# The hand-written order of the passage and the routing in an RWKV and mixture-of-experts kernel, rearranged at nine places

## The chip, the cores and the metric

The kernel runs on one core of a Trainium2 chip. The metric is the device time of one execution in microseconds (us), the median of three runs. The engines are TensorE (PE, matrix products and transposes), VectorE (DVE), ScalarE (ACT), GpSimd (POOL) and SyncE (SP, which only issues transfers). Each runs its own list of instructions strictly in the order in which it is written; semaphores tie the lists together.

## The reference

Input x has 4 sequences of 1024 rows with 512 channels in float32. The block computed is

```
x = x + layernorm(attention(layernorm(x)))     # RWKV linear attention
x = x + layernorm(ffn(layernorm(x)))           # shared expert + routed experts
attention: k, v, r = mixed(x) @ Wk, Wv, Wr
           out_t = (e1*num + e2*v_t) / (e1*den + e2)      # recurrence over t, with a running maximum
           result = (sigmoid(r) * out) @ Wo
router:    scores = sigmoid(x @ gate_w.T); the best 4 of 8 groups, then the best 6 of 64 experts
shared:    relu(x @ up.T)**2 @ down.T
routed:    each expert takes its first 128 tokens in order: relu(xd @ w1)**2 @ w2, times the gate
```

The position of a token in its expert's list is a running count over all tokens before it, so the routing of the 8 tiles is a chain.

## The kernel before

The 4096 rows are 8 tiles of 512 rows (`NT = 8`), each tile 4 row blocks (`ST`) and 4 channel chunks (`CK`). The program has three stages. A loop of seven *periods* carries the attention; an unrolled *passage* finishes tile 7 of the attention, and does the routing of all tiles and the shared expert of tiles 0 to 2; then come 64 routed experts between the shared expert of tiles 3 to 7, and the last layernorm. Each engine has its own `passage()`, a plain list of calls. The order of these calls is the schedule: nothing else sets it, and a call that waits for a semaphore holds up everything below it in the same list.

The names that matter, each with the engine on which it runs:

- PE: `output(t, c)` is the projection by Wo of tile t from chunk c; `logits(bank, r)`, `score_turn(bank, r)` (two small transposes that bring the scores back by rows), `places(bank, r)` (14 small products that count the tokens chosen so far), `table_add(r)`; `routing_turn(r, c)` transposes a chunk of tile r for the router; `up(k, j)` and `down(k, j)` are 12 matmuls each of the shared expert, tile k, piece j.
- ACT: `y_square(t, s)` sums the squares of a row block of the attention's output out of PSUM (layernorm statistics), after all of `output(t, ...)`; `h_copy(bank, r, c)` brings a transposed chunk to SBUF, and `logits` waits for four of them; `seed`, `above`, `below`, `exp_both`, `room`, `boost`, `recip_log`, `recip_exp` are the steps of the recurrence of one chunk; `y_scale`, `ln3_row`, `scores`, `score_copy`, `h_hi`, `relu_read`, `s_round`, `squared` are one to three activations each.
- DVE: `gap_scan`, `den_scan`, `num_scan` are scans over 512 positions; `num_gated`, `recip_times_sum`, `recip_times_num` and `refined` end a chunk of the recurrence and give `rw`, which `output` takes; `ln3(t)` takes the statistics of the residual of tiles 6 and 7; `group_scores`, `group_tops`, `groups_picked`, `group_experts`, `experts_chosen`, `counted` and `hots` are the routing of a tile; `h_rest` and `s_rest` split an operand into a high and a low part for the shared expert.
- POOL: `add_prev(t, c)` starts two accumulating transfers (256 KB each) from one SBUF tile into another, which add the previous state to the denominator (`den_added`) and to the numerator (`num_added`); `ln2_inv_std(t)` is two small instructions after the squares of tile t; `add_residual(t)` is an accumulating transfer of 1 MB from memory, tile t of x.
- SP: `load_raw(2)` and `load_h(1)` are loads of 1 MB; `store_x1(t)` waits for `add_residual(t)`; `store_h(t)` stores the normalized tile; `store_gates(r)` stores 128 KB of gates of tile r, and `experts_chosen(r + 1)` waits for it, since it writes the same buffer; `load_shared_h`, `store_shared`, `store_turned` belong to the shared expert.

Three dependences are used further down. `ln3_row(7, s)` on ACT may write its buffer only when `store_h(6)` has landed. `counted(r)` on DVE waits for `places(r)` on PE, which waits for `experts_chosen(r)` on DVE:

```python
            def places(bank, k):
                pe.wait_ge(S["h_copied"], CK * min(NT, k + 2))
                pe.wait_ge(S["sel_ready"], k + 1)
                pe.wait_ge(S["seen_ready"], k + 1)
```

And the helper of the added waits, where u is 4 t + c and `sums` is 1 for the denominator and 2 for the numerator:

```python
        def prev_in(eng, u, sums):
            if by_dma(u):
                eng.wait_ge(S[f"{('den', 'num')[sums - 1]}_added{u % 2}"], 16 * (u // 2 + 1))
```

Of the kernel before, what the change touches and what calls it, by code (L numbers as in the profile page):

```python
# [15 lines left out]
CK = C // P  # L16
# [4 lines left out]
NT = N // TT  # L21
# [26 lines left out]
def sandwich(nc, t):  # L48

    ctx = ExitStack()  # L50
    with ctx:
        arena_base = (nc.sbuf_base + 31) // 32 * 32
        places = {"": arena_base}
# [287 lines left out]
        def _(sp):  # L341
# [102 lines left out]
            def passage():  # L444
                load_h(0)
                prev_in(sp, CK * 6 + 3, 2)
                store_x1(5)
                store_h(5)
                load_raw(2)
# [16 lines left out]
                first_weights("w1", w1_sb, 0)  # L466
                load_shared_h(1)
                store_turned(3)
                load_h(4)
                store_gates(1)  # L470
                store_shared(0)
                load_shared_h(2)
                store_gates(2)
# [75 lines left out]
        def _(pe):  # L549
            even, odd = banks  # L550
# [218 lines left out]
            def passage():  # L769
# [10 lines left out]
                output(7, 1)  # L780
                output(7, 2)
                score_turn(turn_bank, 0)
# [20 lines left out]
                logits(turn_bank, 2)  # L803
                places(route_bank, 1)
                down(0, 2)
# [12 lines left out]
                score_turn(turn_bank, 3)  # L818
                places(route_bank, 2)
                down(0, 5)  # L820
# [37 lines left out]
                down(1, 6)  # L858
                down(1, 7)
                up(2, 0)  # L860
                logits(turn_bank, 6)
                places(route_bank, 5)
# [11 lines left out]
                score_turn(turn_bank, 7)  # L874
                places(route_bank, 6)
                down(2, 1)
# [109 lines left out]
        def _(act):  # L986
# [401 lines left out]
            def passage():  # L1388
# [22 lines left out]
                y_square(6, 0)  # L1411
                h_copy(even[:, 0, :], 0, 0)
                y_square(6, 1)
                h_copy(even[:, 1, :], 0, 1)
                above(7, 2)
                below(7, 2)
                y_square(6, 2)
                seed(7, 3)
                exp_both(7, 2)
                y_square(6, 3)  # L1420
# [3 lines left out]
                recip_exp(7, 1)  # L1424
                h_copy(even[:, 2, :], 0, 2)
# [278 lines left out]
        def _(pool):  # L1704
# [86 lines left out]
            def passage():  # L1791
                add_prev(7, 0)
                add_prev(7, 1)
                ln3_inv_std(5)
                ln2_inv_std(6)
                add_prev(7, 2)
                add_residual(6)
                sd_rest(0)
                ln2_inv_std(7)
                scale_and_offset(3, NT - 2)  # L1800
                add_residual(7)
                sd_rest(1)
                scale_and_offset(3, NT - 1)
# [72 lines left out]
        def _(dve):  # L1876
# [526 lines left out]
            def passage():  # L2403
# [65 lines left out]
                ln3(NT - 1)  # L2469
                groups_picked(1)  # L2470
                group_experts(1)
                s_rest(0, 2)
                experts_chosen(1)
# [46 lines left out]
                h_rest(2, 0)  # L2520
                s_rest(1, 7)
                group_experts(5)
                h_rest(2, 1)
                h_rest(2, 2)
                experts_chosen(5)
                h_rest(2, 3)
                counted(5, route_bank)
# [176 lines left out]
```

## Time and profile before

| | us |
|---|---|
| median of 3 runs | 1163.97 |
| lowest and highest run | 1162.46, 1166.84 |
| the profiled execution | 1160.25 |
| its span, first to last instruction | 1158.5 |

| engine | busy us | share |
|---|---|---|
| PE | 1082.4 | 93% |
| DVE | 821.2 | 71% |
| ACT | 749.8 | 65% |
| POOL | 363.2 | 31% |

The page of the profile cuts the span into 40 slices. PE is busy nine tenths or more in nearly all; the slices that fall below lie at the start, at the end, and around 400 to 540 us, which is the passage. Since the median lies 3.7 us above the profiled execution, times inside the span are read as differences. Times in the text are counted from the span's start. Line numbers are those of the kernel before; every line below the change moves by two in the kernel after.

### The profile page before, as it was taken

The page shows a single profiled execution, that of the slowest core. Times are in us where ns is not written, and L with a number is a line of the kernel's source. Part 1 is how long each engine was busy: PE and PEld are TensorE (multiplying, and loading weights), DVE is VectorE, ACT ScalarE, POOL GpSimd, SP SyncE. Part 2 cuts the span into 40 slices and gives each one's busy share as a digit, 9 for nine tenths or more (in the row PEclk, how much of TensorE's full clock was granted, in tenths as well). Part 3 has the DMA queues.
Part 4 walks back from the last instruction along what each step waited for, and adds up shares of the span by engine and source line. Part 5 has one row for each costly group of instructions (what it writes and reads, how often), then busy time and mean ns, then how long its engine had stood idle before and what let it go on. Part 6 is the DMA issues. An engine that isn't in the chain of part 4 may idle for free.

```text
span 1158.5 us, 16362 instructions
## 1 busy us (share of the span) xinstructions
PE 1082.4 (93%) x5208; PEld 805.1 (69%) x5208; DVE 821.2 (71%) x1928; ACT 749.8 (65%) x1308; POOL 363.2 (31%) x326
## 2 busy tenths in 40 slices
PE   5989999999999975988999899999999999999983
PEld 3646657474756642767877678888888888888851
DVE  4599999999999887887979744454454445445384
ACT  2686889999999887844252345665575566556352
POOL 1021423423242221200000035454544454454265
PEclk9989999999999988999999999999999999999997
DMA  8433264563636657984442269999999999997897
GB/s 311 167 92 73 46 155 102 156 140 94 145 74 128 135 120 188 277 293 159 125 150 78 80 178 255 250 272 271 259 252 283 256 252 265 274 261 208 223 340 299
DMA packets 89765, 222.52 MB, mean 192 GB/s; under 512 B 11344, under 2 KB 11472, under 8 KB 87248
## 3 DMA queue, kind: packets, MB, share of 16 engines
q1 hardware_dynamic: 60720, 156.98, 38.1%
q0 software_dynamic: 28960, 64.50, 30.2%
q8 instruction: 42, 0.69, 0.2%
q14 instruction: 43, 0.35, 0.1%
HBM read 145.93 MB, written 59.28 MB: 177 GB/s over the span
## 4 chain that ended last, share of the span: by engine, by line
PE 53%; DVE 3%; issue 2%; ACT 1%; POOL 1%; DMA 0%; POOLq 0%; DVEq 0%; ACTq 0%
PE bank L911 10%; PE bank L722 5%; PE bank L724 5%; PE bank L723 5%; PE bank L740 5%; PE bank L741 5%; PE bank L742 5%; PE bank L926 3%; PE bank L927 3%; PE bank L928 3%; PE bank L900 2%; DVE stats L2647 1%; PE bank L564 1%; PE bank L554 1%; PE bank L596 1%
## 5 line engine op out<-in xcount | busy, mean ns | idle before, releaser
L1837 POOL DMA_INDIRECT ysh<-k_sb,mixf x64 | 135.8, 2121 | 44.2 <-DMA ysh<-k_sb,mixf 24.0
L1813 POOL DMA_INDIRECT xres<-h,mixf x48 | 47.5, 989 | 301.9 <-DVE mixf L2566 182.7
L653 PE MATMUL bank<-mix_ring,weights 128*128 128x512 f32 x288 | 127.0, 596 | 1.9 <-DVE mix_ring L1949 1.9
L671 PE MATMUL bank<-weights,rw 128*128 128x512 f32 x256 | 115.5, 605 | 8.6 <-ACT sr L1028 5.9
L1277 ACT ACTIVATE k_sb<-bank 128x512 f32<-128x512 f32 x64 | 38.2, 597 | 113.9 <-PE bank L724 113.9
L2580 DVE TENSOR_TENSOR run_max<-run_max 128x256 f32<-128x256 f32 x64 | 27.2, 426 | 117.4 <-ACT e_split L1626 117.4
L722 PE MATMUL bank<-h_high,ffn_w 128*128 128x512 f32 x256 | 103.2, 403 | 1.8 <-ACT k_sb L1277 1.4
L653 PEld LDWEIGHTS bank<-mix_ring,weights 128*128 128x128 f32 x288 | 54.9, 191 | 68.5 <-issue 65.0
L740 PE MATMUL bank<-ffn_w,s_split 128*128 128x512 f32 x256 | 102.5, 400 | 0.0
L741 PE MATMUL bank<-ffn_w,s_split 128*128 128x512 f32 x256 | 101.0, 395 | 0.0
L724 PE MATMUL bank<-h_high,ffn_w 128*128 128x512 f32 x256 | 100.8, 394 | 0.0
L742 PE MATMUL bank<-ffn_w,s_split 128*128 128x512 f32 x256 | 100.7, 394 | 0.0
L723 PE MATMUL bank<-h_low,ffn_w 128*128 128x512 f32 x256 | 100.4, 392 | 0.0
L671 PEld LDWEIGHTS bank<-weights,rw 128*128 128x128 f32 x256 | 49.5, 195 | 71.4 <-issue 67.2
L2586 DVE TENSOR_TENSOR wkv_split<-wkv,xnd_split 128x1024 fp32r<-128x1024 f32 x48 | 58.8, 1226 | 53.1 <-ACT xnd_split L1634 53.0
L643 PE MATMUL bank<-h_low,ffn_w 128*128 128x512 f32 x240 | 95.1, 396 | 0.0
L911 PE MATMUL bank<-xnT,wkv 128*128 128x128 f32 x768 | 93.7, 275 | 0.1
L911 PEld LDWEIGHTS bank<-xnT,wkv 128*128 128x128 f32 x768 | 89.5, 192 | 0.3 <-issue 0.3
L1776 POOL DMA_DIRECT2D wkv<-recur x31 | 28.1, 907 | 176.2 <-DVE wkv L2023 157.3
L1949 DVE SCALAR_TENSOR_TENSOR mix_ring<-xnd,vecs,xnT 128x512 f32<-128x512 f32 x96 | 70.1, 744 | 1.8 <-PE bank L653 1.6
L1642 ACT ACTIVATE k_sb<-bank,mixf 128x512 f32<-128x512 f32 x64 | 44.1, 688 | 38.7 <-PE bank L928 38.2
L1618 ACT ACTIVATE xnT<-bank 128x512 f32<-128x512 f32 x64 | 37.7, 589 | 38.6 <-PE bank L900 38.6
(261 smaller groups left out, 2741.8 us busy)
## 6 DMA issues: line engine op xcount, KB each, us to landing
wkv<-in_w SPq DMA_DIRECT2D x96, 512.0 KB, 4.8
state<-in_w SPq DMA_DIRECT2D x32, 512.0 KB, 4.9
wkv<-recur POOLq DMA_DIRECT2D x62, 256.0 KB, 4.0
h<-xres SPq DMA_DIRECT2D x8, 1024.0 KB, 4.6
xin<-h SPq DMA_DIRECT2D x8, 1024.0 KB, 7.3
xin<-in_x SPq DMA_DIRECT2D x7, 1024.0 KB, 8.6
xres<-in_x POOLq DMA_DIRECT2D x7, 1024.0 KB, 11.2
x<-xres SPq DMA_DIRECT2D x7, 1024.0 KB, 5.8
```

Of the source, the lines that this page charges most:

```text
L643: return pe.matmul(bank[:, d, :], w_lo[:, ck, cols], hi, start=False, stop=(ck == CK - 1))
L653: mm = pe.matmul(bank[:, d, :], W(j)[:, ck, d * P:(d + 1) * P], mix_slot(4 * j + ck), start=(ck == 0), stop=(ck == CK - 1))
L671: mm = pe.matmul(odd[:, s, :], rw[:, ck, s * P:(s + 1) * P], W(3)[:, ck, :], start=(ck == 0), stop=(ck == CK - 1))
L722: pe.matmul(up_bank, hi, hT_hi[:, ck, :], start=(ck == 0), stop=False)
L723: pe.matmul(up_bank, hi, hT_lo[:, ck, :], start=False, stop=False)
L724: mm = pe.matmul(up_bank, lo, hT_hi[:, ck, :], start=False, stop=(ck == CK - 1))
L740: pe.matmul(y_bank[:, s, :], hi, w_hi, start=(j == 0), stop=False)
L741: pe.matmul(y_bank[:, s, :], hi, w_lo, start=False, stop=False)
L742: mm = pe.matmul(y_bank[:, s, :], lo, w_hi, start=False, stop=(j == SJ - 1 and k < NT - 1))
L911: mm = pe.matmul(e_up_bank[:, i * CAP:(i + 1) * CAP], w1_sb[e % WB][:, ck, i * P:(i + 1) * P], xdT[q][:, ck, :], start=(ck == 0), stop=(ck ...
L1837: pool.indirect_dma_start(t["ysh"], bass.IndirectOffsetOnAxis(ap=scatter_token[:, e % IB:e % IB + 1], axis=0), e_out[q], None, compute_op= ...
L1949: dve.scalar_tensor_tensor(out=mix_slot(n), in0=xnd[:, ck, :], scalar=vecs[:, MK + j, ck:ck + 1], in1=xnT[:, ck, 0:TT], op0=ALU.mult, op1= ...
```

## The change

No instruction is added or removed but two waits on SP; the others stand at another place of the same engine's list.

```diff
 # SP, passage()
                 store_x1(5)
+                prev_in(sp, CK * 7 + 1, 2)
                 store_h(5)
+                prev_in(sp, CK * 7 + 2, 2)
                 load_raw(2)
                 load_h(1)
...
                 first_weights("w1", w1_sb, 0)
+                store_gates(1)
                 load_shared_h(1)
                 store_turned(3)
                 load_h(4)
-                store_gates(1)
+                store_gates(2)
                 store_shared(0)
                 load_shared_h(2)
-                store_gates(2)
 # PE, passage()
                 output(7, 1)
+                score_turn(turn_bank, 0)
                 output(7, 2)
-                score_turn(turn_bank, 0)
                 output(7, 3)
...
+                down(0, 2)
                 places(route_bank, 1)
-                down(0, 2)
...
+                down(0, 5)
                 places(route_bank, 2)
-                down(0, 5)
...
+                places(route_bank, 5)
                 down(1, 7)
                 up(2, 0)
                 logits(turn_bank, 6)
-                places(route_bank, 5)
...
+                down(2, 1)
                 places(route_bank, 6)
-                down(2, 1)
 # ACT, passage()
-                y_square(6, 0)
                 h_copy(even[:, 0, :], 0, 0)
-                y_square(6, 1)
-                h_copy(even[:, 1, :], 0, 1)
+                seed(7, 3)
                 above(7, 2)
                 below(7, 2)
-                y_square(6, 2)
-                seed(7, 3)
+                h_copy(even[:, 1, :], 0, 1)
                 exp_both(7, 2)
-                y_square(6, 3)
                 room(7, 2)
                 recip_log(7, 1)
                 boost(7, 2)
                 recip_exp(7, 1)
+                y_square(6, 0)
...
+                y_square(6, 3)
                 h_copy(even[:, 2, :], 0, 2)
 # POOL, passage()
+                add_prev(7, 2)
                 ln2_inv_std(6)
-                add_prev(7, 2)
 # DVE, passage()
-                ln3(NT - 1)
                 groups_picked(1)
                 group_experts(1)
                 s_rest(0, 2)
+                ln3(NT - 1)
                 experts_chosen(1)
...
-                h_rest(2, 0)
                 s_rest(1, 7)
                 group_experts(5)
+                experts_chosen(5)
+                h_rest(2, 0)
                 h_rest(2, 1)
+                counted(5, route_bank)
                 h_rest(2, 2)
-                experts_chosen(5)
                 h_rest(2, 3)
-                counted(5, route_bank)
```

On ACT, between the rows of `ln3_row(5)` and the copy of chunk 2 of tile 0, the kernel before has this order (`mixf,y_sum` is a square, `xnT` a copy for the router, `recur` the seed, `wkv` a step of the recurrence):

```order
L1167 ACTIVATE xres<-xres,offset,rstd 128x512 x4
L1145 ACTIVATE mixf,y_sum<-bank 128x512
L1208 ACTIVATE xnT<-bank 128x512
L1145 ACTIVATE mixf,y_sum<-bank 128x512
L1208 ACTIVATE xnT<-bank 128x512
L1075 ACTIVATE wkv<-wkv,vecs 128x512
L1082 ACTIVATE wkv<-wkv,vecs 128x512
L1145 ACTIVATE mixf,y_sum<-bank 128x512
L1118 ACTIVATE recur<-carry 128x3
L1089 ACTIVATE wkv<-wkv 128x1024
```

And this is the same place in the kernel after:

```order
L1169 ACTIVATE xres<-xres,offset,rstd 128x512 x4
L1210 ACTIVATE xnT<-bank 128x512
L1120 ACTIVATE recur<-carry 128x3
L1077 ACTIVATE wkv<-wkv,vecs 128x512
L1084 ACTIVATE wkv<-wkv,vecs 128x512
L1210 ACTIVATE xnT<-bank 128x512
L1091 ACTIVATE wkv<-wkv 128x1024
L1100 ACTIVATE wkv<-wkv,vecs 128x512
L1133 ACTIVATE wkv<-wkv 128x512
L1107 ACTIVATE wkv<-wkv,ceiling 128x512
L1139 ACTIVATE wkv<-wkv 128x512
L1147 ACTIVATE mixf,y_sum<-bank 128x512 x4
```

The four squares moved behind the ten instructions between them, and the seed from behind the third square to second place.

On DVE, in the routing of tile 1, the statistics of the residual of tile 7 (`stats<-sr`) stand ahead of the choice of groups in the kernel before:

```order
L2165 MAX xnd<-xnd 128x8 x32
L1897 BN_STATS stats<-sr 128x6 x4
L1903 BN_AGGR mv<-stats 128x2 x4
L2171 TENSOR_TENSOR xnd<-xnd 128x32
L2174 MAX xnd<-xnd 128x8 x4
```

In the kernel after they stand behind the choice of experts and one split (`s_split`), and ahead of `mixf<-xnd`, the chosen experts that `places(1)` reads:

```order
L2202 MATCH_REPLACE xnd<-xnd 128x64 x4
L2324 TENSOR_TENSOR s_split<-k_sb,s_split 128x512
L1899 BN_STATS stats<-sr 128x6 x4
L1905 BN_AGGR mv<-stats 128x2 x4
L2212 TENSOR_SCALAR mixf<-xnd 128x256
```

Twelve rows of the routing moved ahead of the statistics.

## Rows read from the trace of the kernel before

**Rows 1.** Windows: busy us (instructions) of each engine, PEclk granted clock, DMA share.

```profile
433.00:443.00 10.00, 0.18 (x1) 0.00 (x0) 6.49 (x9) 9.78 (x22) 3.08 (x3) 0.76 0.37 118
475.00:500.00 25.00, 20.81 (x136) 16.24 (x133) 19.85 (x94) 15.87 (x23) 4.48 (x8) 0.99 1.05 301
500.00:540.00 40.00, 37.06 (x208) 29.91 (x206) 31.52 (x115) 18.11 (x32) 0.00 (x0) 0.92 0.53 184
```

**Rows 2.** Waits of PE, 380 to 720 us: us in total, times, longest.

```profile
PE bank L564 <- ACT xnT L1208: 10.2, 1, 10.2
PE bank L585 <- issue: 9.5, 5, 4.2
...
PE bank L671 <- DVE rw L2090: 2.7, 2, 1.6
...
PE bank L722 <- DVE h_low L2127: 0.4, 1, 0.4
```

**Rows 3.** Timeline of PE: start, us, instruction, idle before in brackets with its releaser.

```profile
461.43 3.70 PE L671 MATMUL bank<-weights,rw 128*128 128x512 f32 x8 [1.58 <-DVE rw L2090]
...
499.83 0.21 PE L585 MATMUL bank<-mixf 128*128 128x64 bf16 x1 [4.19 <-issue]
...
527.22 0.21 PE L585 MATMUL bank<-mixf 128*128 128x64 bf16 x1 [2.46 <-issue]
...
640.32 0.19 PE L585 MATMUL bank<-mixf 128*128 128x64 bf16 x1 [1.71 <-issue]
...
655.38 1.51 PE L596 MATMUL bank<-state,rw 128*128 128x128 bf16 x24 [0.71 <-DVE state L2263]
```

**Rows 4.** Timeline of DVE.

```profile
437.38 1.28 DVE L1982 TENSOR_TENSOR_SCAN recur<-vecs,recur,k_sb 128x512 f32<-128x512 f32 x1 [3.51 <-ACT recur L1118]
...
452.78 0.69 DVE L2059 TENSOR_TENSOR wkv<-wkv,sr 128x512 f32<-128x512 f32 x1 [2.36 <-DMA wkv<-recur]
...
491.63 2.47 DVE L1897 BATCH_NORM_STATS2 stats<-sr 128x6 f32<-128x512 f32 x4 [3.82 <-DMA sr<-in_x]
...
526.82 0.29 DVE L2210 TENSOR_SCALAR mixf<-xnd 128x256 bf16<-128x256 f32 x1 [4.77 <-DMA h<-xnd]
...
602.15 0.42 DVE L2228 SCALAR_TENSOR_TENSOR xnd<-bank,mixf 128x256 f32<-128x256 f32 x1 [3.45 <-PE bank L588]
```

**Rows 5.** Waits of PE, 700 to 1160 us.

```profile
PE bank L926 <- DVE state_split L2586: 0.4, 1, 0.4
```

**Rows 6.** Timeline of ACT.

```profile
433.22 0.60 ACT L1145 ACTIVATE mixf<-bank 128x512 bf16<-128x512 f32 x1 [1.12 <-PE bank L671]
...
437.12 0.23 ACT L1118 ACTIVATE recur<-carry 128x3 f32<-128x3 f32 x1
...
442.70 0.62 ACT L1208 ACTIVATE xnT<-bank 128x512 f32<-128x512 f32 x1
...
502.05 1.52 ACT L1167 ACTIVATE xres<-sr,offset,rstd 128x512 f32<-128x512 f32 x2 [7.66 <-DMA h<-xres]
```

**Rows 7.** Timeline of POOL.

```profile
442.18 0.93 POOL L1776 DMA_DIRECT2D wkv<-recur  x1 [0.88 <-issue]
```

**Rows 8.** Timeline of SP, the issues of transfers.

```profile
441.06 0.37 SPq L368 DMA_DIRECT2D k_sb<-in_sd  x1
...
519.43 1.03 SPq L434 DMA_DIRECT2D h<-xnd  x1
```

**Rows 9.** DMA issues of 425:427, 442:444, 447:448, 475:477, 491.5:492.5: KB each, us to landing.

```profile
wkv<-recur POOLq DMA_DIRECT2D x2, 256.0 KB, 3.8
wkv<-recur POOLq DMA_DIRECT2D x2, 256.0 KB, 9.3
xres<-in_x POOLq DMA_DIRECT2D x1, 1024.0 KB, 10.2
sr<-in_x POOLq DMA_DIRECT2D x1, 1024.0 KB, 15.7
h<-xres SPq DMA_DIRECT2D x1, 1024.0 KB, 9.9
```

More of the change, by code:

```diff
@@ L1424, in passage @@
                 recip_exp(7, 1)
+                y_square(6, 0)
+                y_square(6, 1)
+                y_square(6, 2)
+                y_square(6, 3)
                 h_copy(even[:, 2, :], 0, 2)
```

## The prediction

> **What bounds the kernel now.** I read the slices of the page first: PE falls below nine tenths only around 400 to 540 us. Then the windows of that stretch, then who PE waits for, and last the timelines of the engines that it waits for. Between 433 and 443 us PE does one instruction while ACT is busy 9.78 of 10 us [rows 1]: ACT is what PE waits for, 10.2 us at logits(0) [rows 2]. After that PE waits in small pieces: 2.7 us for the last two chunks of rw, 0.4 us for a low part, and 9.5 us in five waits ahead of places, which the view calls "issue" [rows 2]. The timeline shows the largest of these at 499.83 (4.19 us), 527.22 (2.46 us) and 640.32 (1.71 us) [rows 3]; the two that are left make 1.1 us. Each ends when DVE has the choice of experts, so DVE's stalls are the cause: 3.82 us for the residual of tile 7 ahead of the first, 4.77 us for the landing of the gates ahead of the second [rows 4]. In 500:540 the granted clock is 0.92 [rows 1], which is 3.2 us of lost work; it lies behind the two longer places waits, where TensorE had been idle and was granted 1.2 instead of 2.4 GHz. I take 1.1 us for each that falls on matmuls, at most 1.6. From 700 us to the final layernorm PE waits 0.4 us in all [rows 5], so what PE gains by the end of the passage is kept to the end, and the sum is made at that end: how much earlier is table_add(7), now at 655.38 [rows 3]?
>
> **Part 1, the squares and the big loads.** ACT is ready for the first square at 432.1, where ln3_row(5) ends, and waits 1.12 us for PE's output(6) [rows 6]. After the change it starts at 432.1 with the copy and the seed. The seed was at 437.12, now at 432.6 [rows 6]; DVE's scan behind it, at 437.38 after 3.51 us of idle time [rows 4], can start at 433.8, when DVE ends what is ahead of it. The squares in a row cost more than interleaved ones, since each waits for the one before (about 0.15 us each, 0.6 in all). So the copy that frees logits(0) goes from 442.70 [rows 6] to 442.2: 1.1 earlier, less 0.6. **The 10.2 us wait shrinks by only 0.5 us**, because ACT is full there.
>
> POOL now issues add_prev(7, 2) ahead of ln2_inv_std(6). Before, it waited for the squares until 438.95 and issued at 442.18 [rows 7]. With the scan 3.6 us earlier its last input is ready 3.0 us earlier, so it issues at 439.1. The two transfers took 9.3 us to land where the two 1 MB loads were issued in the same 2 us (441.06 [rows 8]), and 3.8 us where nothing else ran [rows 9]. The change holds those loads until the numerator has landed, at about 444, so I take 4. The ends are 3.8 and 9.3. DVE's num_gated(7, 2), which waited for this landing at 452.78 [rows 4], then starts at 449.9, when DVE has done what is ahead of it, and the wait is gone. What is queued behind SP's two added waits: store_h(5) (its data come at 432.1, the first added wait is long over: nothing), the two loads (3.5 us later; their readers on ACT and PE come at 455 and 465 us, over 10 us behind the issue, which covers the 9.9 us of a 1 MB transfer in a crowd [rows 9]), store_x1(6) and all of SP below it. ln2_inv_std(6), now behind add_prev, is ready at 443.4; y_scale(6) asks for it at 443.6: nothing.
>
> **Part 2, score turn.** Ahead of output(7, 2) it comes at 454 instead of 459.5. The scores that it needs are ready at 453, since the recip steps ahead of them no longer wait for the slow landing. group_scores(0) stands ahead of the last refined on DVE, so rw of chunk 3 comes at 456.2 instead of 461.4, and the wait of 1.58 us [rows 3] goes, like the 1.10 us for chunk 2 and the 0.4 us for the low part. Sum of parts 1 and 2 on PE: 0.5 + 1.1 + 1.6 + 0.4, and 0.3 for the small turn that no longer stands alone, is **3.9 us** at up(0, 1).
>
> **Part 3, statistics and places(1).** DVE did the statistics of tile 7 (2.9 us) as soon as its residual landed, at 491.6 [rows 4], and then 4.9 us of choice. Now the choice is done while the residual is under way; 2.9 us of statistics stand ahead of experts_chosen(1). The landing should move to 489 (next paragraph), so the choice is ready at 492.3 instead of 499.7. PE reaches the place at 491.5, does down(0, 2) first (2.9 us; its input is ready at 488.5), and finds the choice ready. The 4.19 us wait [rows 3] and 1.1 us of low clock go: PE is 9.2 us ahead.
>
> But ACT does not follow. ln3_row(7) waited 7.66 us, until 502.05, for store_h(6) [rows 6], which took 9.9 us [rows 9] behind store_x1(7) and so behind the residual. DMA is full from 475 to 500 (share 1.05 [rows 1]), so landings move with the start of that crowd, not with PE. The crowd starts with loads that wait for store_x1(6), that is for add_residual(6): 10.2 us from its issue [rows 9], now with two held loads beside it. From that, 2 to 2.5 us earlier; the rest of the crowd is issued 3.9 us earlier. I take **2.5 us** for store_h(6), with ends of 4.2 earlier (it follows PE) and 1.4 later. Then scores(2) is ready at 501.3, and score_turn(2) gets a new wait of some 3.4 us; PE stands 6.0 us ahead instead of 9.2.
>
> **Part 4, gates and places(2).** store_gates(1), at 519.43 [rows 8], goes ahead of a load and a store and is issued near 503; the 4.77 us stall of DVE [rows 4] goes. store_gates(2) moves ahead too, with nothing on PE behind it. PE's 2.46 us wait [rows 3] and 1.1 us of low clock go; down(0, 7) then waits 1.0 us for its low part, because counted(2) is only freed by places(2), now behind down(0, 5). 6.0 + 2.5 + 1.1 - 1.0 is **8.6 us** at up(1, 0).
>
> **Part 5, tiles 5 to 7.** places(5) moves ahead of down(1, 7), where the choice is now early; DVE's 3.45 us wait [rows 4] goes. Of it PE sees nothing: up(2, 0) waits 0.5 us for h_rest(2, 2) and (2, 3), now behind counted(5), and score_turn(6) loses places as its cover, 0.4 us: 7.7 us. The choice of tile 6 is ready, so a wait of 1 us ahead of it goes, but places(6) stands behind down(2, 1), 2.9 us, and DVE's counted(6) with it: DVE is 6.8 us ahead of its old time, and from here on it paces PE (640.32 and 655.38 already waited for it [rows 3]). The wait at places(7) grows from 1.7 to some 3 us. **At table_add(7): 6.8 us.**
>
> In a sentence of its own: the Trainium skill, "DMA: Bandwidth & Descriptors", section "Queues, rings and completion order", says that each DMA engine takes turns packet by packet between the queues with work. The row that bears on it is 9.3 against 3.8 us [rows 9], so the trace agrees for the small transfers; by the same rule the held loads take turns with add_residual(6), which is rival A.
>
> **Sum.** 1160.25 - 7 = 1153.3 for an execution like the profiled one. The median of before lies 3.7 us higher, so I give 1163.97 - 7 = 1157.0. About 0.5% (5.8 us, below 1158.1) is what a measurement of this kernel can tell from no change.
>
> **Rivals.** A: the crowd does not start earlier. Loads of 2 MB that used to end before add_residual(6) was well on its way now run beside it; if its 10.2 us become 14 (the later residual, issued into the crowd, took 15.7 [rows 9]), store_x1(6) and the crowd come as late as before, and store_h(6) lands 0 to 1.4 us later than before. For it: share 1.05. Against: 10.2 us was measured with one of these loads in flight. PE is then 3.5 us ahead at score_turn(2), gains 2.5 in part 4, loses 2 in part 5: 3.5 to 4.5 us, 1160.
>
> B: the landings follow PE (4.2 us) and part 5 costs less, since DVE's early choice absorbs places(6): 8 to 10 us, 1155.
>
> C, slower: places(1), (2) and (6) behind a down. Each holds DVE's counted by up to 2.9 us, 8.7 in all; DVE paces the end of the passage. It decides where DVE's stalls stay: if store_h(6) lands over 5 us later than before, the 3.9 us of the front are used up by that wait and 8.7 us of places come on top of nothing: 1163.97 + 8.7 less what the gates give (0 to 4.8), 1168 to 1173. Against it: DVE idles 8.5 of the 40 us from 500 to 540 [rows 1], so most of it is covered.
>
> D: no effect. The front's 3.9 us end in the wait for store_h(6), and the places waits come back elsewhere: 1164.
>
> **How the numbers follow.** Forecast (5.5 to 8 us) 0.55; A 0.22; B 0.13; D 0.06; C 0.04. Faster by over 0.5%: most of the forecast (0.46) and B, 0.59. Slower: C and an unlucky median, 0.05. Within: 0.36. The range reaches from B's 1154, with a little for the median of three, to the edge of A, 1162.
>
> **What would show it.** Part 1: idle ahead of logits(0) still near 10 us, wkv<-recur to landing near 4, no wait at num_gated. Part 2: no wait at output(7, 3). Part 3: no wait ahead of places(1), a new one of 2 to 4 us at score_turn(2) for ACT, ACT's wait for store_h(6) longer than 7.7. Part 4: no wait for the gates. Part 5: a wait of 2 to 3 us at places(7). It would be wrong if add_residual(6) or store_h(6) lands at another time than taken, or if a wait longer than these turns up after 690 us.

## The result, and the profile after

| | us |
|---|---|
| before, median of 20 (range) | 1164.89 (1158.91 to 1171.35) |
| after, median of 20 (range) | 1159.98 (1152.80 to 1164.20) |
| after / before | 0.995, 95% interval 0.9933 to 0.9966 |
| profiled execution of after | 1160.30, span 1158.5 |

The change saves 4.9 us by the medians, 5.8 us by the ratio; 7 were forecast. The two profiled executions have the same span, 1158.5 us, so the saving can't be read from their ends. That of before (1160.25) lay 4.6 us under its median; that of after (1160.30) lies 0.3 us above its own.

The windows of after. Columns: as in [rows 1].

```profile
433.00:443.00 10.00, 1.59 (x9) 0.89 (x10) 7.47 (x10) 9.72 (x21) 3.54 (x4) 0.65 0.47 114
475.00:500.00 25.00, 22.65 (x136) 18.19 (x137) 15.73 (x87) 15.36 (x24) 2.60 (x5) 0.93 1.06 330
500.00:540.00 40.00, 38.03 (x238) 30.55 (x237) 34.31 (x159) 21.02 (x40) 0.00 (x0) 1.00 0.59 203
630.00:645.00 15.00, 12.21 (x71) 9.87 (x70) 8.97 (x45) 3.20 (x6) 0.00 (x0) 0.77 0.04 10
```

Against [rows 1]: ACT is as full as before ahead of logits(0). In 500:540 PE is busy 38.0 us at the full clock, before 37.1 us at 0.92. The second line has lost clock (0.99 to 0.93), and the last, around places(7), shows a stretch at 1.2 GHz that before didn't have.

Waits of PE, 380 to 720 us, after:

```profile
PE bank L566 <- ACT xnT L1210: 8.4, 1, 8.4
...
PE bank L587 <- issue: 3.0, 2, 2.8
PE bank L556 <- ACT xnT L1210: 2.7, 2, 2.3
PE bank L742 <- DVE s_split L2324: 2.0, 3, 1.2
PE bank L742 <- issue: 1.7, 1, 1.7
```

The waits for `rw` of [rows 2] are gone, and so is the 0.4 us for a low part ahead of up(0, 0) (the view of after has one of 0.4 us too, but at up(2, 0), where part 5 forecast 0.5). The waits ahead of places fell from 9.5 us in five to 3.0 in two. New are 2.3 us for a turned chunk (`xnT`) and 1.7 us ahead of down(0, 0).

PE's timeline has the places where that happens, and the stretch behind places(7):

```profile
475.05 0.47 PE L742 MATMUL bank<-ffn_w,s_split 128*128 128x512 f32 x1 [1.66 <-issue]
...
486.76 0.80 PE L556 MATMUL bank<-ident,xin 128*128 128x128 f32 x4 [2.30 <-ACT xnT L1210]
...
526.74 0.50 PE L742 MATMUL bank<-ffn_w,s_split 128*128 128x512 f32 x1 [1.15 <-DVE s_split L2324]
...
634.55 0.21 PE L587 MATMUL bank<-mixf 128*128 128x64 bf16 x1 [2.79 <-issue]
...
635.84 0.63 PE L743 MATMUL bank<-ffn_w,s_split 128*128 128x512 f32 x1
...
640.54 0.49 PE L724 MATMUL bank<-h_high,ffn_w 128*128 128x512 f32 x1
...
652.44 0.73 PE L598 MATMUL bank<-state,rw 128*128 128x128 bf16 x10 [0.69 <-DVE state L2265]
```

The wait of 1.15 us at 526.74 is the one forecast for down(0, 7) (1.0), and 2.79 us is the one forecast for places(7) (some 3). Behind places(7) a matmul of down(2, 4) takes 0.63 us instead of the 0.39 it takes at the full clock; the twelve last 5.3 us instead of 2.8 (places6_back, below).

The landings, DMA issues of 438:442 (first line) and of 455:500 (the other two); columns as in [rows 9]:

```profile
wkv<-recur POOLq DMA_DIRECT2D x2, 256.0 KB, 3.7
...
ht<-xnT SPq DMA_DIRECT2D x2, 1024.0 KB, 15.7
...
k_sb<-in_sd POOLq DMA_DIRECT2D x1, 1024.0 KB, 15.6
```

In before the same window 455:500 has these two at:

```profile
ht<-xnT SPq DMA_DIRECT2D x2, 1024.0 KB, 13.0
...
k_sb<-in_sd POOLq DMA_DIRECT2D x1, 1024.0 KB, 10.1
```

add_prev(7, 2) lands in 3.7 us as forecast (9.3 in [rows 9]). But two transfers further down take longer: the accumulation of the shared expert's matrix (`k_sb`, sd_rest(0)) 15.6 instead of 10.1 us, and the turned tiles (`ht`) 15.7 instead of 13.0. sd_rest(0) is issued 5.6 us earlier than in before, 41.4 us behind the passage's first matmul, but lands at 57 us like before, and its readers now come earlier. no_hold, below, shows what part the hold has in it. ACT has a wait for each (2.4 and 2.7 us), and one for store_h(6), 400 to 690 us:

```profile
ACT xres L1169 <- DMA h<-xres: 4.0, 1, 4.0
...
ACT ffn_w L1199 <- DMA k_sb<-in_sd: 2.4, 1, 2.4
```

and, at the place of the turned chunk, ACT's timeline:

```profile
486.11 1.09 ACT L1210 ACTIVATE xnT<-bank 128x512 f32<-128x512 f32 x2 [2.67 <-DMA ht<-xnT]
...
498.25 1.52 ACT L1169 ACTIVATE xres<-sr,offset,rstd 128x512 f32<-128x512 f32 x2 [4.00 <-DMA h<-xres]
```

ln3_row(7) starts at 498.25 instead of 502.05 [rows 6]; the passage starts 1.2 us earlier in this execution, so 2.6 us of it are the change's (2.5 were forecast). Its wait is shorter than before, 4.0 instead of 7.66: ACT was late by itself.

**One measure for all kernels.** What lies ahead of the passage differs by up to 4.6 us between executions: output(6, 0), the passage's first matmul, starts at 417.29 in before, 416.09 in after and 420.67 in front_back. So the tables count from that matmul. "table 0" and "table 7" are the starts of table_add(0) and table_add(7), "end" is the end of the span, "scatters" is the time from the issue of the first of the 64 scatters to that of the last. before's table 7 is 655.38 less 417.29, 238.1. The ratio is not the quotient of the two medians; for places6_back that would be 0.9947.

| kernel | table 0 | table 7 | end | scatters | time / before (95%) |
|---|---|---|---|---|---|
| before | 71.7 | 238.1 | 741.2 | 399.8 | 1 |
| after | 71.3 | 236.4 | 742.4 | 405.8 | 0.995 (0.9933 to 0.9966) |
| again | 70.0 | 234.0 | 740.5 | 406.0 | 0.9963 (0.9944 to 0.9982) |
| places6_back | 71.1 | 229.1 | 740.3 | 411.1 | 0.9928 (0.9907 to 0.9949) |
| places7_later | 71.0 | 231.4 | 739.4 | 406.2 | 0.9936 (0.9914 to 0.9959) |
| turned_first | 68.8 | 233.8 | 740.2 | 406.3 | 0.9949 (0.9927 to 0.997) |
| gates_back | 69.8 | 234.8 | 741.0 | 405.9 | 0.9991 (0.996 to 1.0021) |
| ln3_back | 73.4 | 237.1 | 742.9 | 406.7 | 0.9996 (0.9976 to 1.0016) |
| front_back | 71.6 | 235.8 | 738.3 | 399.8 | 0.9965 (0.9926 to 1.0005) |
| no_hold | 66.9 | 230.6 | 736.9 | 406.0 | 0.996 (0.9938 to 0.9983) |
| half_before | 71.6 | 237.8 | 740.8 | 399.3 | 0.9959 (0.9931 to 0.9987) |
| half_p6 | 70.3 | 228.2 | 730.9 | 399.3 | 0.9883 (0.9829 to 0.9937) |
| p6_scatter_first | 71.4 | 231.0 | 734.0 | 400.6 | 0.9923 (0.9894 to 0.9952) |
| combined | 66.7 | 225.8 | 729.3 | 400.8 | 0.9905 (0.9869 to 0.994) |

Two things stand out. The change gains 4.1 us at up(0, 0), the first call behind parts 1 and 2 (it stood 47.3 us behind the passage's first matmul, now 43.2; score_turn(0) moved from 42.2 to 36.5, but that counts the output(7, 2) that it now precedes), but 0.4 at table 0 and 1.7 at table 7, where 6.8 were forecast. And from table 7 to the end, after needs 2.9 us more than before.

### The profile page after: what moved, and what is told of

The parts are those of the page before. It is cut to its first block, busy times and chain, and to the rows that moved or that the text cites. A ratio compares the mean times of both kernels' runs of the same rounds, so it can differ in the third digit from the quotient of the medians.

```text
span 1158.5 us, 16364 instructions
## 1 busy us (share of the span) xinstructions
PE 1085.2 (94%) x5208; PEld 805.3 (70%) x5208; DVE 821.3 (71%) x1928; ACT 748.4 (65%) x1308; POOL 353.9 (31%) x326
## 4 chain that ended last, share of the span: by engine, by line
PE 36%; issue 11%; DMA 5%; POOL 4%; DVE 4%; ACT 3%; SPq 0%; POOLq 0%; ACTq 0%; DVEq 0%
PE bank L913 6%; PE bank L724 3%; PE bank L726 3%; PE bank L725 3%; PE bank L742 3%; PE bank L744 3%; PE bank L743 3%; DMA xnd<-ysh 2%; DMA ht<-xnT 2%; POOL xres L1815 2%; PE bank L928 2%; PE bank L929 2%; PE bank L930 2%; PE bank L902 1%; DMA ysh<-k_sb,mixf 1%
## 5 line engine op out<-in xcount | busy, mean ns | idle before, releaser
L1839 POOL DMA_INDIRECT ysh<-k_sb,mixf x64 | 124.4, 1944 | 111.5 <-DMA ysh<-k_sb,mixf 97.0
L1815 POOL DMA_INDIRECT xres<-h,mixf x48 | 51.4, 1071 | 262.6 <-DVE mixf L2568 181.7
L673 PEld LDWEIGHTS bank<-weights,rw 128*128 128x128 f32 x256 | 49.8, 196 | 68.8 <-issue 67.6
## 6 DMA issues: line engine op xcount, KB each, us to landing
xres<-in_x POOLq DMA_DIRECT2D x7, 1024.0 KB, 11.8
```

Source lines behind the costliest of these rows:

```text
L673: mm = pe.matmul(odd[:, s, :], rw[:, ck, s * P:(s + 1) * P], W(3)[:, ck, :], start=(ck == 0), stop=(ck == CK - 1))
L1815: pool.indirect_dma_start(xd_sb[q], None, t["h"], bass.IndirectOffsetOnAxis(ap=gather_token[:, q:q + 1], axis=0)).then_inc(S[f"xd_loaded{q ...
L1839: pool.indirect_dma_start(t["ysh"], bass.IndirectOffsetOnAxis(ap=scatter_token[:, e % IB:e % IB + 1], axis=0), e_out[q], None, compute_op= ...
```

## The experiments

My theory after the result: three things eat the gain. The crowd of transfers behind the held loads (at table 0), the stretch at 1.2 GHz behind the wait at places(7), and the chain of scatters at the end, which doesn't follow PE. The rival: all of it is variation from one execution to the next.

**The same kernel once more.** No edit.

> The changed kernel once more, for what repeats in its trace. 'The passage' is counted from the first matmul of output(6, 0) to the first of table_add(7): 238.1 us before, 236.4 us after in the profiled executions. Theory P (PE's list and the waits ahead of it set the passage): it repeats within 1 us, with the wait of 2.8 us at places(7) and the stretch of 6.8 us at 1.2 GHz behind it. Theory S (the scatter-add transfers of the experts, one after the other, set the end): the time from the last scatter to the end repeats within 1 us, but the moment of the last scatter against PE's last down varies by some us, and with it the whole time. Against the kernel before: 0.993 to 0.997.

Table 7 came at 234.0, not 236.4. Half of the difference stands already at the turned chunk (69.5 against 70.7): the transfers landed a little sooner, so the waits there are 0.42 instead of 1.66 us at down(0, 0) and 1.85 instead of 2.30 us at the chunk. The other half is a stretch of 3.4 us at 1.2 GHz, behind the 2.30 us wait, that this execution lacks. So one profiled execution of a kernel is good to some 2.5 us at table 7, and the change is worth 1.7 to 4.1 there. The stretch behind places(7), the scatters' 406 us and the late end came again.

**places(6) back ahead of down(2, 1).**

```diff
-                down(2, 1)
                 places(route_bank, 6)
+                down(2, 1)
```

> The changed kernel with places(6) ahead of down(2, 1) again, as before. If the swap is what makes DVE pace the end of the passage (my part 5): places(7) waits 1 us or less instead of 2.8 us, TensorE keeps 2.4 GHz behind it, table_add(7) comes 2 to 4 us earlier than in the changed kernel, and down(2, 2) no longer waits 0.5 us; ratio to the kernel before 0.991 to 0.994. If the end of the passage is set by something else, places(6) waits for the choice and nothing is won: 0.995.

Table 7 at 229.1, 9.0 us ahead of before, and no low clock; the window around places(7) in this kernel:

```profile
630.00:650.00 20.00, 18.42 (x122) 14.95 (x121) 16.54 (x52) 6.57 (x13) 0.00 (x0) 1.00 0.03 8
```

Against the two executions of after that is 4.9 and 7.3 us. What happened ahead of the moved call blurs this, so it is better counted from score_turn(7), which stands just ahead of it: from there to table_add(7) after and again need 40.3 us each, and places6_back and the three kernels further down with the same order (half_p6, p6_scatter_first, combined) 34.7 each. Moving this one call had cost 5.6 us. Yet the end moved by 0.2 us from that of again: the scatters now take 411.1 us.

**places(7) behind down(2, 4).** The wait's cause stays and a down of 2.8 us covers it.

```diff
-                places(route_bank, 7)
                 down(2, 4)
+                places(route_bank, 7)
```

> The changed kernel with places(7) behind down(2, 4). Theory P: down(2, 4) fills the wait of 2.8 us, the low clock of 6.8 us does not come (2.6 us of work), counted(7) comes no later; table_add(7) 5 us earlier than in the changed kernel, ratio to the kernel before 0.990 to 0.992. Theory S: the passage is 5 us shorter just the same, but only part of it reaches the end of the kernel, ratio 0.993 to 0.995.

Table 7 at 231.4, 2.6 to 5.0 us ahead of the two executions of after, with no low clock there. From score_turn(7) it takes 35.6 us, 4.7 less than after. So wait and clock together are most of the 5.6 us that places(6) cost.

**The store of turned tile 1 ahead of two loads of weights on SP.**

```diff
+                store_turned(1)
                 first_weights("w2", w2_sb, 1)
                 first_weights("w1", w1_sb, 2)
-                store_turned(1)
```

> The changed kernel with the store of tile 1's transposed rows (store_turned(1)) ahead of two weight loads of 0.5 MB on SP. ACT waited 2.7 us in the changed kernel for this store before it could copy tile 2's chunk, PE 2.3 us behind it, and PE was no longer ahead of the kernel before at that point. If that landing is what takes the gain of the front: ACT's wait is gone or under 1 us, up(0, 4) comes 2 us earlier; up to 2 us reach score_turn(2), 0.993 to 0.995 in time. If the DMA crowd as a whole is late, store_h(6) lands later or the same and nothing is won at score_turn(2): 0.995.

Table 0 at 68.8, 1.2 us ahead of again, but table 7 at 233.8, no gain. The wait for the turned chunk goes, but the next landing, store_h(6), comes no earlier: ln3_row(7) starts 81.6 us behind the passage's first matmul, in again 81.8, and PE waits 1.81 us at score_turn(2) instead of 0.79.

**Gates' stores back in their old place.**

```diff
-                store_gates(1)
                 load_shared_h(1)
                 store_turned(3)
                 load_h(4)
-                store_gates(2)
+                store_gates(1)
                 store_shared(0)
                 load_shared_h(2)
+                store_gates(2)
```

> The changed kernel with store_gates(1) and store_gates(2) at their old places on SP. By my part 4 DVE waits 4 to 5 us for the landing ahead of experts_chosen(2) again, and PE waits 1 to 2.5 us at places(2), now behind down(0, 5); table_add(2) comes 2 to 4 us later than in the changed kernel (120.5 and 118.1 us from the start of the passage), table_add(7) 0 to 3 us later. If DVE's stall was covered anyway: no difference.

DVE waited 1.54 us for the gates, not the 4 to 5 that I had expected, and PE did not wait at places(2), but 2.00 us at down(0, 7) instead of 1.15. table_add(2) came 2.2 us later than in again (120.3 against 118.1; at table 0 the two are level), with a stretch at 1.2 GHz of 3.4 us behind that wait; of that 0.8 is left at table 7. The time says 0.9991, more than the trace lets expect, but its interval meets that of after.

**The statistics of tile 7 back ahead of the choice.**

```diff
+                ln3(NT - 1)
                 groups_picked(1)
                 group_experts(1)
                 s_rest(0, 2)
-                ln3(NT - 1)
                 experts_chosen(1)
```

> The changed kernel with the statistics of tile 7's residual ahead of groups_picked(1) again. By my part 3 DVE waits for the residual to land before it chooses, places(1) comes 4 to 5 us later (86 to 87 us from the start of the passage instead of 82.2 and 79.4), score_turn(2) 3 to 5 us later, and 2 to 4 us of it are left at table_add(7). The chain of scatter-adds takes up some of it: its length from first to last falls from 406 towards 400 us, and the end comes 0 to 2 us later. If the swap of places(1) and down(0, 2) alone covers the stall: no more than 1 us at score_turn(2).

score_turn(2) came at 87.7 instead of 85.5 and 83.6, table 7 at 237.1. But the edit did not do that. 2.1 and 3.4 us of it stand already at table 0, behind a wait of PE for the turned chunk:

```profile
492.48 1.12 PE L556 MATMUL bank<-ident,xin 128*128 128x128 f32 x4 [6.25 <-ACT xnT L1210]
```

The transfer that ACT waited for there (6.62 us) was issued at 470.29, 14 us before DVE came to the moved statistics, so this is variation from one execution to the next. Counted from table 0, score_turn(2) is 0.1 and 0.7 us later than in after and again, and table 7 no later (163.7 us; 165.1 and 164.0). DVE did wait for the residual, as the edit meant it to:

```profile
489.83 2.47 DVE L1899 BATCH_NORM_STATS2 stats<-sr 128x6 f32<-128x512 f32 x4 [5.17 <-DMA sr<-in_x]
```

Yet the choice of experts (`mixf<-xnd`) came only 1.2 us later, 77.6 instead of 76.5 us behind the passage's first matmul and ahead of PE, which comes to places(1) at 79.4 in again and later in after, since in after it waits for a transfer too, the gates of tile 0:

```profile
492.56 0.29 DVE L2212 TENSOR_SCALAR mixf<-xnd 128x256 bf16<-128x256 f32 x1 [3.67 <-DMA h<-xnd]
```

So the trace shows no more than 0.7 us for this part on PE. This kernel's time is that of before (0.9996, and its interval lies above that of after); what makes it as slow as that is open, as the trace doesn't show it.

**Parts 1 and 2 taken back.** Squares, add_prev, both SP waits and the score turn as before; the rest as after.

```diff
-                prev_in(sp, CK * 7 + 1, 2)
                 store_h(5)
-                prev_in(sp, CK * 7 + 2, 2)
...
-                score_turn(turn_bank, 0)
                 output(7, 2)
+                score_turn(turn_bank, 0)
...
+                y_square(6, 0)
                 h_copy(even[:, 0, :], 0, 0)
-                seed(7, 3)
+                y_square(6, 1)
+                h_copy(even[:, 1, :], 0, 1)
                 above(7, 2)
                 below(7, 2)
-                h_copy(even[:, 1, :], 0, 1)
+                y_square(6, 2)
+                seed(7, 3)
                 exp_both(7, 2)
+                y_square(6, 3)
...
-                add_prev(7, 2)
                 ln2_inv_std(6)
+                add_prev(7, 2)
```

> The changed kernel with the whole front as before: squares interleaved with the copies, ln2_inv_std(6) ahead of add_prev(7, 2), no waits for the previous sums on SP, score_turn(0) behind output(7, 2). What stays: statistics of tile 7, gates, places, splits. By my parts 1 and 2 up(0, 0) comes 4 us later than in the changed kernel (by its score_turn(0): 42.2 instead of 36.5 us). If the crowd of transfers takes that gain away, as the wait of 2.3 us behind the store of tile 1 suggests, table_add(0) comes less than 1 us later and table_add(7) less than 1.5 us later: ratio to the kernel before 0.995 to 0.997. If the front's gain is kept: 3 to 4 us later at table_add(7), and a ratio of 0.998 to 1.000.

score_turn(0) back at 42.1, up(0, 0) at 47.2, table 0 at 71.6, table 7 at 235.8. At table 0 this is the 71.3 of after: the 4.1 us of the front, taken with its hold, are worth nothing there. The rest of the change gains 2.3 us without them.

**Only the two waits on SP taken back.**

```diff
-                prev_in(sp, CK * 7 + 1, 2)
                 store_h(5)
-                prev_in(sp, CK * 7 + 2, 2)
```

> The changed kernel without the two added waits on SP. By my part 1 the two transfers of the previous sums of chunk 2 take 8 to 9 us again instead of under 4, num_gated(7, 2) waits for them, and score_turn(0) comes about 3 us later than in the changed kernel (36.5 to 37.0 us from the start of the passage); table_add(0) comes less than 1 us later, since the crowd of transfers sets that place, and table_add(7) less than 1 us. If the hold delays the crowd: table_add(0) and all behind it come 1 to 2 us earlier without it.

I had expected score_turn(0) some 3 us later; it came at 36.7, as with the waits. DMA issues of 440:446 in this kernel show that the transfers are slow again:

```profile
wkv<-recur POOLq DMA_DIRECT2D x2, 256.0 KB, 9.2
```

but ACT hardly waits for them (0.2 us), since POOL issues them 3 us earlier by the new order alone. Waits of ACT, 400 to 690 us:

```profile
ACT xres L1167 <- DMA h<-xres: 7.3, 1, 7.3
```

That is the longer wait for store_h(6), now that ACT isn't late itself. The trace shows where the hold costs. add_residual(6) is issued 29.6 us behind the passage's first matmul with and without the hold, with it 2.9 us behind the first held load, without it 9. DMA issues of 425:450 in after, then in this kernel:

```profile
xres<-in_x POOLq DMA_DIRECT2D x1, 1024.0 KB, 11.3
```

```profile
xres<-in_x POOLq DMA_DIRECT2D x1, 1024.0 KB, 9.2
```

store_x1(6) on SP waits for it, and everything below in SP's list waits for store_x1(6). SP in after, then in this kernel:

```profile
456.95 0.36 SPq L411 DMA_DIRECT2D x<-xres  x1
```

```profile
458.20 0.36 SPq L411 DMA_DIRECT2D x<-xres  x1
```

Behind the passage's first matmul that is 40.9 us with the hold and 38.8 without; before had 40.5. So with the hold the crowd starts no earlier than before, and its loads of weights (41.3 us; 39.2 without) come at the same moment as sd_rest(0) (41.4 and 41.5). The matrix's accumulation and the turned tiles take less time in this kernel, DMA issues of 455:500:

```profile
ht<-xnT SPq DMA_DIRECT2D x2, 1024.0 KB, 13.1
...
k_sb<-in_sd POOLq DMA_DIRECT2D x1, 1024.0 KB, 11.8
```

Table 0 at 66.9 and table 7 at 230.6: against the two executions of after, the hold costs 3.1 to 4.4 us at the first and 3.4 to 5.8 at the second. Other kernels bear it out at table 0: the eight that keep the whole front and the place of store_turned(1), after and again among them, stand at 69.8 to 73.4, and combined, the other one without the hold, at 66.7. With the hold add_residual(6) takes 11.3 to 11.8 us, without it 9.2 and 8.9, and ln3_row(7), which waits for store_h(6), starts at 81.5 to 82.2 with it and at 79.6 and 79.2 without. Against front_back, which has neither the hold nor the new order of the front, this kernel is 4.7 us ahead at table 0 and 5.2 at table 7: that is what the new order is worth alone. The time (0.996, and 0.995 for after) doesn't confirm the cost of the hold; each interval is 2 to 3 us wide to either side.

**Scatters of half the rows**, in before and in places6_back. Each scatter moves 64 of its 128 tokens, so half of the routed results are left out of the sum.

```diff
-                pool.indirect_dma_start(t["ysh"], bass.IndirectOffsetOnAxis(ap=scatter_token[:, e % IB:e % IB + 1], axis=0), e_out[q], None,
+                pool.indirect_dma_start(t["ysh"], bass.IndirectOffsetOnAxis(ap=scatter_token[0:64, e % IB:e % IB + 1], axis=0), e_out[q][0:64, :], None,
```

> The kernel before, with each expert's scatter-add cut to the first 64 of its 128 places: the other half of the routed results is left out. All other work stays. Theory S (the chain of 64 scatter-adds, each waiting for the landing of the one before, sets the end once the passage is short): in the kernel before the chain just keeps up with PE, so little is won, 0.995 to 1.000, and the time from PE's last down to the end stays near 44 us. Theory P (PE alone sets the end): the same, 0.998 to 1.000. The run is the partner of the next.

> The changed kernel with places(6) back ahead of down(2, 1), and the same half of the scatter-adds left out. Its passage is 9 us shorter than that of the kernel before (229.1 against 238.1 us), but with whole scatters its end came only 1 to 8 us earlier. Theory S: with half scatters the last one no longer lags, the time from PE's last down to the end falls from 52.5 to about 44 us, and the whole 9 us show against the run before this one: ratio to the kernel before 0.987 to 0.991. Theory P: no different from whole scatters, 0.9928.

With short scatters PE's lead of 9.6 us at table 7 (237.8 less 228.2) is there at the end to the last tenth: 740.8 less 730.9. With full ones, places6_back had 0.9 us of it left. The waits of POOL, 690 to 1160 us, tell why. Before:

```profile
POOL xres L1813 <- ACT k_sb L1642: 118.3, 42, 3.0
POOL ysh L1837 <- DMA ysh<-k_sb,mixf: 24.0, 17, 4.4
```

After:

```profile
POOL ysh L1839 <- DMA ysh<-k_sb,mixf: 97.0, 33, 4.7
POOL xres L1815 <- ACT k_sb L1644: 72.7, 27, 2.9
```

places6_back:

```profile
POOL ysh L1839 <- DMA ysh<-k_sb,mixf: 150.1, 48, 5.2
POOL xres L1815 <- ACT k_sb L1644: 44.3, 20, 2.9
```

and with half scatters (half_p6):

```profile
POOL xres L1815 <- ACT k_sb L1644: 123.3, 41, 3.2
```

Each scatter adds to `ysh` and waits until the one before has landed. Where ACT, fed by PE, is what POOL waits for, the 64 scatters last 399.8 us, PE's own pace. In places6_back POOL waits 48 times for a landing, and the last scatter goes out 11.3 us behind PE's pace (411.1 less 399.8). DMA issues of 700:1080, before, then places6_back:

```profile
ysh<-k_sb,mixf POOLq DMA_INDIRECT x60, 5.5
```

```profile
ysh<-k_sb,mixf POOLq DMA_INDIRECT x58, 6.1
```

One that lands in 6.1 us, with 0.3 us of issue ahead of it, is longer than the 6.35 us (399.8 over 63 intervals) that an expert takes at PE's pace; at 5.5 it is shorter, and a half one takes 4.4. The margin is some 0.5 us, so an execution can fall on either side.

**Scatter ahead of gather on POOL**, on top of places6_back, since the gather of a later expert stood on the same queue ahead of a scatter that is late.

```diff
-                if within(e, EB + 1):
-                    gather(e + EB + 1)
...
...
+                if within(e, EB + 1):
+                    gather(e + EB + 1)
```

> The changed kernel with places(6) back ahead of down(2, 1), and on POOL each expert's scatter-add issued ahead of the gather for the fifth expert behind it instead of after it. If the scatters lag because each stands behind a gather in POOL's queue: the time from the first to the last scatter falls from 411 towards 400 us, the time from PE's last down to the end from 52.5 towards 44 us, and the ratio to the kernel before is 0.985 to 0.990. If their landing is slow for other traffic (the weight loads of SP): 411 us stay, and the ratio is 0.9928 as without this edit.

The scatters take 400.6 us and the end comes at 734.0, 6.3 us earlier than in places6_back. In the time the two can't be told apart (0.9923 and 0.9928), where 0.985 to 0.990 was expected.

**The parts that gained, together**: no added waits on SP, places(6) ahead of down(2, 1), scatter ahead of gather.

> The changed kernel with three edits that each shortened a part: no added waits on SP, places(6) back ahead of down(2, 1), and each scatter-add ahead of the gather on POOL. If the three are independent: score_turn(0) at 36.5 to 37 us from the start of the passage, table_add(0) at 67, table_add(7) at 225 to 227 (234.0 and 236.4 in the changed kernel, less 4 to 5 for the waits and 4 to 5 for places(6)), 400 us from the first to the last scatter, 44 us from PE's last down to the end, so some 10 us less than in the changed kernel: ratio to the kernel before 0.983 to 0.988. If the earlier loads meet something else or DVE paces the routing: table_add(7) at 229 and 0.989 to 0.992.

Table 7 at 225.8, inside what was expected; scatters 400.8 us, no low clock from logits(0) on. Its last scatter goes out at:

```profile
1074.90 1.55 POOL L1835 DMA_INDIRECT ysh<-k_sb,mixf  x1 [4.26 <-DMA ysh<-k_sb,mixf]
```

which in after is:

```profile
1087.28 1.55 POOL L1839 DMA_INDIRECT ysh<-k_sb,mixf  x1 [4.43 <-DMA ysh<-k_sb,mixf]
```

Its median is 1151.24 us, ratio 0.9905 (0.9869 to 0.994): faster than before, by 11 us. Against after (0.995) it is some 5 us faster by the ratios, but the two intervals overlap slightly. The ratio expected was lower (0.983 to 0.988).

**Which reading of a trace foretells the time?** For the eleven rows of the table with full scatters (without before), I set the gain by the ratio (1 less the ratio, times 1164) beside two gains of one profiled execution. The gain at table 7 is on average 5.4 us, the timed one 5.7; their difference scatters by 2.0 us, about the half-width of the ratios. The gain at the end is on average 2.5, 3.1 less than the timed one, with a scatter of 2.8 around that. So in the timed executions PE's lead is mostly kept, and the comparison of two ends is off by some 3 us to one side on average. All eleven are compared with one and the same execution of before, which lay 4.6 us under its median, so an error of that one shows in all. One cause fits: the profiled execution of before had no late scatters, while its typical one has some. half_before, where they can't be late, is 3.5 us faster than before by the medians (1161.37 to 1164.86), though the two traces end within 0.4 us of each other. That the typical execution of before has late scatters wasn't seen in a trace, as there is only the one.

## Why the prediction came near, and which steps failed

- **The front (parts 1 and 2).** Right: logits(0) comes 0.6 us earlier behind the passage's first matmul (0.5 forecast; 8.4 us stand in the view since a small turn moved into the gap), wkv<-recur lands in 3.7, the waits for rw are gone, and PE is 4.1 us ahead at up(0, 0), in again 3.6 (3.9 forecast at up(0, 1)). score_turn(0) was forecast at 454; it comes at 452.62 in an execution whose passage starts 1.2 us earlier.
- **The step that failed: the crowd of transfers starts "2 to 2.5 us earlier", and the two loads held back by SP's added waits cost nothing.** The loads' readers did get them in time. But the loads now ran beside add_residual(6), for which store_x1(6) and all of SP below it wait: store_x1(6) came 40.9 us behind the passage's first matmul, before 40.5, without the hold 38.8. sd_rest(0) then took 15.6 us, 11.8 without the hold, and the turned tiles 15.7, without it 13.1. That is the 1.66 and 2.30 us of PE at 475.05 and 486.76 (0.42 and 1.85 in again), and by no_hold 3.1 to 4.4 us at table_add(0). It was rival A's mechanism at a smaller size: add_residual(6) took 11.3 us (9.2 without the hold), not A's 14, and the crowd did not start earlier, as A says; but store_h(6) did land earlier than before, which A denies. Nor was the hold needed: the earlier issue alone did its work.
- The Trainium skill, "DMA: Bandwidth & Descriptors", section "Queues, rings and completion order", says that a DMA engine takes turns packet by packet between queues that have work. The rows agree for the small transfers, 3.7 us with the loads held and 9.2 without. By the same rule the held loads take turns with add_residual(6), and its 11.3 us beside them, 9.2 without, agree; I had named this as rival A and left it out of the sum.
- **Part 3.** No wait at places(1), as forecast, and store_h(6) lands 2.6 us earlier (2.5 forecast). The new wait of 3.4 us at score_turn(2) didn't come: PE had already lost the time in the crowd. It stood 4.6 (after) and 6.5 us (again) ahead there; 6.0 were forecast, right for the wrong reason. The 2.5 us for store_h(6) was luck of the same kind: without the hold, whose delay the sum did not have, it comes 5.2 us earlier (no_hold) and PE is 8.7 us ahead at score_turn(2). And ln3_back shows that the statistics' new place, which part 3 starts from, is worth at most 0.7 us on PE in the trace: in after the choice waits 3.67 us instead for the gates of tile 0, a wait that the prediction did not have.
- **Part 4.** The waits came out as forecast (none ahead of places(2), 1.15 us at down(0, 7) for 1.0). At table_add(2) PE was 6.5 and 8.9 us ahead, for 8.6 at up(1, 0).
- **Part 5.** The wait at places(7) grew to 2.79 us, as forecast, but it was priced as a wait alone. 1.2 GHz stood behind it for 6.8 us, and the twelve matmuls of down(2, 4) took 2.5 us more. I had charged 1.1 us of clock to the two waits that went and nothing to the one that grew. From score_turn(7) to table_add(7), places6_back shows the whole price of moving places(6): 5.6 us, where the sum had 0.9.
- **"What PE gains by the end of the passage is kept to the end."** In the profiled executions this failed: of 9.0 us in places6_back 0.9 were left. The 0.4 us that PE waits from 700 us on were the wrong row to ask, since POOL's scatters end last, not PE. In the times it held on average over the eleven kernels, 5.4 us at table 7 and 5.7 timed, so it is likely not what cost the forecast its 1 to 2 us; for after alone the intervals are too wide to say.
- **The size.** Against 6.8 us at table_add(7) the two profiled executions show 1.7 and 4.1, the times 4.9 by the medians. The sum came that near because its errors went both ways. It had nothing for the hold (3.4 to 5.8 us) and 0.9 for places(6) (5.6 us), and it had too little for the rest: combined, with neither of the two costs, is 12.3 us ahead at table_add(7), where the sum without part 5's price for places(6) gives 7.7. The chance of 0.36 for "within 0.5%" holds what happened: by the medians the gain is 0.42%, by the ratio 0.50%.

## What to carry to other kernels

A transfer that is held back isn't free when its own reader can wait: list every transfer that it then runs beside, and ask for each who waits for it. Price a wait of TensorE with the clock behind it, for a wait that grows as for one that goes. Two profiled executions can differ at their ends by more than a small change is worth: compare them at a point that stands close to the change, counted from a point just ahead of it (ln3_back's loss stood ahead of its edit), and look for a second chain (here the scatters) before saying that a gain is kept.

## What the runs showed of the hardware that I had not expected

- A wait of 2.79 us at places(7) was followed by 6.8 us at a granted 1.2 GHz; the waits of 4.19 and 2.46 us in before [rows 3] were followed by 3.4 us each, and the one of 1.71 us by none. The length of the wait alone doesn't tell the length of the stretch.
- Scatters that add, of 128 rows each, land in 5.5 us at the median where POOL is paced by PE and in 6.1 where it isn't; of 64 rows, in 4.4. Half the rows save only a fifth.
- With the scatter issued ahead of the gather on the same queue, scatters land in 5.6 us and gathers in 6.2; the other way round 6.1 and 5.5. What is issued second pays. Why after falls behind PE's pace only from about 920 us on is open; the other traffic of that stretch wasn't changed in any run.
